# Four chunks in one weighing instruction: the attentions with several heads of a graph network

## The chip, the cores and the metric

One Trainium2 chip, one of its cores. The metric is the device time of one execution in microseconds (us). A run has an uncertainty of about 0.1%: three executions of the kernel before lie between 3646.95 and 3651.25.

## The reference

Input are 3125 nodes of 256 features and 50000 edges (sorted by destination), each with a type. Four layers follow, each added to the nodes' features: two graph convolutions with attention (GAT), a network of four experts whose gate is a GAT of its own, an attention over typed relations, and a network of eight experts. What matters here is the GAT, cut:

```python
def _gat_conv(x, src, dst, W, a_src, a_dst, b, heads, out_c):
    h = (x @ W).reshape(n, heads, out_c)
    s = jnp.einsum('nhc,hc->nh', h, a_src)
    d = jnp.einsum('nhc,hc->nh', h, a_dst)
    e = leaky_relu(s[src] + d[dst], 0.2)
    e = jnp.exp(e - segment_max(e, dst)[dst])
    alpha = e / (segment_sum(e, dst)[dst] + 1e-16)
    msg = h[src] * alpha[:, :, None]
    return segment_sum(msg, dst).reshape(n, heads * out_c) + b
```

It runs three times: with 8 heads of 32 columns (first convolution), with 1 head of 256 columns (second convolution), and with 4 heads of 4 columns over 32768 edges and 2048 nodes (the gate of the first network).

## The kernel before

**Layout.** Edges are sorted by tiles of 128 destination nodes and cut into chunks of 128 edges, each chunk of one tile: 416 chunks for the convolutions, 288 for the gate. Four chunks (`QUAD`, `K` in the code) are a quad, 32 chunks (8 quads, `BQ`) a block: 13 blocks for the convolutions, 9 for the gate. `fused_attention` (line 2279) works on all of it and is called for each of the three attentions; its tiles have the names `c_a_` (both convolutions) and `t_a_` (the gate's) in the profile.

**What becomes of a chunk.** GpSimd gathers the features and scores of its 128 source nodes with one indirect DMA (line 2514) into `rows`, which holds 16 quads, so two blocks; a gather waits only until TensorE has summed the quad 16 before. VectorE makes a marker `onehotT` (which edge belongs to which node, line 2381) per quad, with which TensorE spreads the destinations' scores (`expand`, line 2623). Per block there is a softmax (`softmax`, lines 2407 to 2458): VectorE waits for all gathers of the block, adds the scores (line 2417), finds running maxima with scans and several transposes on TensorE; ScalarE forms the exponentials and writes the weights into the last columns of `rows` (line 2596). Then VectorE **weighs** the rows in place, each head's columns times its weight (`weigh`, line 2393 for several heads, 2389 for one). TensorE multiplies the weighed rows by a one-hot matrix (`sum_quad`, line 2641: two matmul records per chunk), into one of four banks of PSUM (all four chunks in one bank for the gate's narrow rows), and VectorE **adds** the 273 columns of the result to the tile's sums `agg` (`add`, line 2403).

**Order.** VectorE's order is written out by hand. After the softmax of block k come the eight quads of that block; in each, chunk after chunk, the weighing of this quad's chunk and the adding of the previous quad's chunk, with the marker for the next block behind the second add where it isn't made already:

```python
for n in range(K if k else 0):
    if n in by_vector:
        weigh(before, n)
    if i:
        add(before - 1, n)
    if n == 1 and k < NB and i >= MARKS:
        mark(q)
```

An add waits for its sum (semaphore `summed`) and for the add before it (`wait_after(v, added, n)`), since two may fall on the same tile. TensorE's sum waits for its chunk's weighing (`weighed`), for the one-hot of ScalarE (`ready`) and for the add that frees its bank (`added`). GpSimd's queue holds the gathers alone, in order; SP's queue loads lane numbers and stores the markers. In the gate's attention TensorE also computes the experts' products between the quads (lines 906 and 916).

With one head (second convolution) VectorE weighs two chunks of a quad and ScalarE the other two.

Of the kernel before, what the change touches and what calls it, by code (L numbers as in the profile page):

```python
# [9 lines left out]
ALU = mybir.AluOpType  # L10
# [3 lines left out]
P = 128  # L14
# [54 lines left out]
def wait_after(eng, sem, value):  # L69

    if not (isinstance(value, int) and value <= 0):
        eng.wait_ge(sem, value)
# [2206 lines left out]
def fused_attention(nc, c, g, name, table, node_parts, heads, width, agg, tables, beside=None, aside=None, marks=None):  # L2279
# [7 lines left out]
    H, K, BC, NB = heads, QUAD, g.block, g.blocks  # L2287
# [3 lines left out]
    RQ = 2 * BQ  # L2291
# [6 lines left out]
    MARKS = 4 if beside is None else 2  # L2298
    BANKS = 4
    by_vector = (0, 1) if H == 1 else range(K)  # L2300
    parts_flat = node_parts[:, :, :, :].rearrange("p t a n -> p (t a n)")
    agg_flat = agg[:, :, :].rearrange("p t w -> p (t w)")
    reset_fwd, reset_bwd, prefix, suffix = (tables.masks[:, n, :, :] for n in range(4))
    with ExitStack() as s:
        def sb(n, shape, dt=F32):
            return s.enter_context(nc.sbuf_tensor(f"{name}_{n}", shape, dt))
# [4 lines left out]
        def sem(n):  # L2311
            return s.enter_context(nc.semaphore(f"{name}_{n}"))

        rows = sb("rows", [P, RQ, K, RW])
# [25 lines left out]
        measured, ready, weighed, scaled, summed, added, zeroed = (  # L2340
            sem(n) for n in ("measured", "ready", "weighed", "scaled", "summed", "added", "zeroed"))
# [26 lines left out]
        with nc.Block() as block:  # L2368
            @block.vector
            def _(v):  # L2370
# [13 lines left out]
                def weigh(q, k):  # L2384
                    if (q % BQ, k) == (0, 0):
                        v.wait_ge(weights_kept, q // BQ + 1)
                    mine = rows[:, q % RQ, k, :]
                    if H == 1:
                        nc.vector.tensor_scalar(mine[:, 0:width], mine[:, 0:width], mine[:, width:width + 1], None,
                                                ALU.mult).then_inc(weighed, 1)  # L2390
                    else:
                        per_head = mine[:, 0:width].rearrange("p (h n) -> p h n", h=H)
                        nc.vector.tensor_tensor(per_head, per_head, mine[:, width:width + H].unsqueeze(2)  # L2393
                                                .broadcast_to([P, H, width // H]), ALU.mult).then_inc(weighed, 1)

                def add(q, k):
                    if k == 0:
# [76 lines left out]
                for k in range(NB + 1):  # L2474
                    for i in range(BQ):
                        q, before = k * BQ + i, (k - 1) * BQ + i
                        if aside is not None:
                            aside.quad = q
# [7 lines that stand above are left out]
                            if n and aside is not None:  # L2486
                                aside.resume(aside_steps)
                        if k == 0 and i >= MARKS:
                            mark(q)
                        for n in range(6 if k == 0 and aside is not None else 0):  # L2490
                            aside.resume(aside_steps)
                        for p in pieces(k, i - 1) if i else ():
                            beside.vector(v, p)
                    for n in range(K if k else 0):
                        add(k * BQ - 1, n)
                    for p in pieces(k, BQ - 1):
                        beside.vector(v, p)
                    if k < NB:
                        softmax(k)
                    for spot in range(BQ, BQ + GAPS):  # L2500
                        for p in pieces(k, spot):
                            beside.vector(v, p)
# [105 lines left out]
            def _(pe):  # L2608
# [19 lines left out]
                def sum_quad(q):  # L2628
                    pe.wait_ge(ready, q + 1)
                    if q % BQ == 0:  # L2630
                        pe.wait_ge(weights_kept, q // BQ + 1)
                        pe.wait_ge(most_kept, q // BQ + 1)
                        pe.wait_ge(has_kept, q // BQ + 1)
                    for k in range(K):
                        n = q * K + k
                        if k in by_vector:
                            pe.wait_ge(weighed, q * len(by_vector) + k + 1)
                        else:
                            pe.wait_ge(scaled, q * (K - len(by_vector)) + k - len(by_vector) + 1)
                        wait_after(pe, added, q * K if one_bank else n + 1 - BANKS)  # L2640
                        nc.tensor.matmul(psA[:, n % BANKS, 0:RW], onehot[:, q % RING, k, :], rows[:, q % RQ, k, :],  # L2641
                                         start=True, stop=True).then_inc(summed, 1)
# [37 lines left out]
                for k in range(NB + 1):  # L2680
                    for i in range(BQ):
                        if k < NB:
                            expand(k * BQ + i)
                        if k:
                            sum_quad((k - 1) * BQ + i)
                        beside_spot(k, i)
                        if aside is not None:
                            aside.resume_due(aside_steps, k * BQ + i)
                    if k < NB:
                        turn_scores(k)  # L2690
# [13 lines left out]
def graph_attention(nc, c, g, name, x, norm, W, att_src, att_dst, bias, heads, scratch, out, h_rows, again=None,  # L2704
# [10 lines left out]
    with ExitStack() as s:  # L2715
# [38 lines left out]
        with nc.Block() as block:  # L2754
            @block.vector
            def _(v):
# [4 lines left out]
                split_parts(step, d_part, [node_parts[:, :, k, :] for k in range(PARTS)], rest[:, :, :])  # L2761
        agg = sb("agg", [P, g.slots, AW])
        fused_attention(nc, c, g, f"{name}_a", table, node_parts, H, HC, agg, tables, beside=beside, aside=aside, marks=marks)

        share = sb("share", [P, g.slots, H])
# [977 lines left out]
```

## Time and profile before

| | us |
|---|---|
| median of three runs | 3649.16 |
| lowest and highest | 3646.95, 3651.25 |
| profiled execution, its own time | 3654.86 |
| its span in the trace | 3653.0 |

A profile shows one execution. The page gives each engine's busy time; over the whole span TensorE (PE) is busy for 69%, VectorE (DVE) 61%, GpSimd (POOL) 47% and ScalarE (ACT) 35%. Other views answer what a mean over stages can't: a table by stretches (each engine's busy time in it, the number of instructions, the granted TensorE clock, where 1.00 is 2.4 GHz and 0.50 is 1.2 GHz), groups of instructions by line and shape (busy time, mean duration in ns, then the engine's idle time ahead of them and what ended it), waits (who waited for whom, in total, times, longest), and timelines (start, duration, instruction, then in brackets the idle time ahead and what ended it). A start-to-start distance can be shorter than a duration, as the end of one instruction overlaps the start of the next.

### The profile page before, as it was taken

What the parts mean: (1) busy time and instruction counts of PE and PEld (TensorE: products, weight loads), DVE (VectorE), ACT (ScalarE), POOL (GpSimd) and SP (SyncE); (2) the same over time, 40 slices, a digit from 0 to 9 for tenths busy, and PEclk for the clock granted to TensorE, in tenths of its full rate; (3) what the DMA queues carried; (4) which work ended last, traced back from release to release, by engine and by line L of the source; (5) the groups of instructions that cost most, each with busy time, mean ns of one, the idle gap of its engine ahead of it and who ended that gap; (6) DMA issues with size and microseconds to landing.
All of it is one profiled execution on the core that took longest, in us unless ns stands there. A gap on an engine that the chain in (4) does not pass through costs nothing. (4 is left out here: it accounts for less than half of the span.)

```text
span 3653.0 us, 50098 instructions
## 1 busy us (share of the span) xinstructions
PE 2534.5 (69%) x11473; PEld 1622.8 (44%) x11474; DVE 2218.2 (61%) x6246; ACT 1279.9 (35%) x3283; POOL 1732.9 (47%) x1896
## 2 busy tenths in 40 slices
PE   0455566533665652799975878888827877999998
PEld 0333344332433431566653543333315657565556
DVE  5567777757775647244435768888778878233233
ACT  0233334323554553355542210000018964323323
POOL 1277777407777760477720167777717850000000
PEclk9778778766887886699986975555559988999999
DMA  2655665414445551312241169999936764000001
GB/s 76 135 147 156 156 158 154 91 49 135 133 130 119 135 113 61 65 32 33 57 42 46 61 245 354 352 352 354 352 98 197 226 191 119 1 1 0 0 0 35
DMA packets 377324, 471.45 MB, mean 129 GB/s; under 512 B 99408, under 2 KB 315622, under 8 KB 377022
## 3 DMA queue, kind: packets, MB, share of 16 engines
q0 software_dynamic: 82944, 223.79, 23.5%
q1 hardware_dynamic: 267768, 222.00, 20.1%
q10 hardware_dynamic: 26438, 23.66, 2.0%
q8 instruction: 70, 1.15, 0.1%
q14 instruction: 104, 0.85, 0.1%
HBM read 373.50 MB, written 95.79 MB: 128 GB/s over the span
## 5 line engine op out<-in xcount | busy, mean ns | idle before, releaser
L2514 POOL DMA_INDIRECT c_a_rows<-table,g_src_col x832 | 810.5, 974 | 351.7 <-issue 235.9
L2641 PE MATMUL c_a_psA<-c_a_rows,c_a_onehot 128*128 128x273 f32 (+1 forms) x1664 | 521.1, 449 | 100.9 <-ACT c_a_rows L2573 72.8
L1099 POOL DMA_INDIRECT r_a_rows<-table,r_a_slot x416 | 394.9, 949 | 128.2 <-issue 102.4
L2403 DVE TENSOR_TENSOR c_agg<-c_agg,c_a_psA 128x273 f32 (+1 forms) x832 | 356.2, 428 | 121.4 <-PE c_a_psA L2641 85.4
L2641 PEld LDWEIGHTS c_a_psA<-c_a_rows,c_a_onehot 128*128 128x128 f32 x1664 | 320.9, 213 | 225.1 <-ACT c_a_rows L2573 124.6
L1129 PE MATMUL r_a_psE<-r_query_parts,r_a_onehotT 128*128 x1248 | 342.0, 412 | 103.3 <-DVE r_store L1064 92.1
L2514 POOL DMA_INDIRECT t_a_rows<-table,g_src_col x288 | 273.3, 949 | 228.3 <-POOLq L2754 140.8
L2563 ACT ACTIVATE c_a_onehot<-iota,g_lane_col 128x128 f32<-128x128 f32 x832 | 265.7, 390 | 307.6 <-PE c_a_psA L2641 284.0
L3596 DVE SCALAR_TENSOR_TENSOR xs<-l_e_psY,l_gate,xs 128x256 f32 (+1 forms) x200 | 83.5, 477 | 345.6 <-PE l_e_psY L3536 345.3
L3557 ACT ACTIVATE l_e_hidden<-l_e_psH,l_bias,l_scale 128x512 f32<-128x512 f32 (+1 forms) x224 | 162.8, 732 | 360.5 <-PE l_e_psH L3524 360.1
L1413 POOL TENSOR_TENSOR r_c_rows<-r_c_rows,r_store 128x256 f32<-128x256 f32 x312 | 202.4, 677 | 120.7 <-DMA r_c_rows<-spill 119.8
L1484 PE MATMUL r_c_psA<-r_c_rows,r_c_onehot 128*128 128x261 f32 x832 | 210.1, 397 | 49.2 <-POOL r_c_rows L1413 26.7
L1484 PEld LDWEIGHTS r_c_psA<-r_c_rows,r_c_onehot 128*128 128x128 f32 x832 | 151.0, 191 | 108.3 <-DVE r_sums L1508 48.4
L1129 PEld LDWEIGHTS r_a_psE<-r_query_parts,r_a_onehotT 128*128 128x128 bf16 x1248 | 121.1, 120 | 171.6 <-issue 118.0
L1354 ACT ACTIVATE r_b_val<-r_b_ps 104x512 f32<-104x512 f32 x4 | 2.4, 597 | 542.5 <-PE r_b_ps L1314 542.5
L3524 PE MATMUL l_e_psH<-l_xT,l_w 128*128 (+2 forms) x448 | 182.5, 553 | 7.2 <-PEq L3698 7.0
L3524 PE MATMUL l_e_psH<-l_e_hidden,l_w 128*128 128x512 f32 (+1 forms) x448 | 181.1, 547 | 0.0
L3536 PE MATMUL l_e_psY<-l_wo,l_e_hidden 128*128 128x256 f32 x800 | 180.7, 379 | 0.0
L2393 DVE TENSOR_TENSOR c_a_rows<-c_a_rows 128x256 f32<-128x256 f32 x416 | 170.5, 420 | 2.6 <-ACT c_a_rows L2596 1.2
L3536 PEld LDWEIGHTS l_e_psY<-l_wo,l_e_hidden 128*128 128x128 f32 x800 | 151.4, 190 | 38.3 <-issue 10.3
L916 PE MATMUL t_a_beside_psY<-f_w,t_a_beside_hidden 128*128 128x256 f32 x640 | 152.6, 389 | 9.1 <-ACT t_a_beside_hidden L925 9.1
L2654 PE MATMUL c_a_psZ<-ident,c_a_z 128*128 128x128 f32 (+1 forms) x39 | 14.1, 430 | 207.6 <-DVE c_a_z L2421 207.6
(607 smaller groups left out, 4593.6 us busy)
## 6 DMA issues: line engine op xcount, KB each, us to landing
spill<-r_a_rows SPq DMA_DIRECT2D x104, 512.0 KB
r_c_rows<-spill SPq DMA_DIRECT2D x104, 512.0 KB, 4.9
c_a_lanes<-g_lane_rows SPq DMA_DIRECT2D x104, 128.0 KB, 4.0
c_a_rows<-table,g_src_col POOLq DMA_INDIRECT x832
g_marks<-c_a_onehotT SPq DMA_DIRECT2D x104, 128.0 KB, 3.5
c_a_onehotT<-g_marks SPq DMA_DIRECT2D x104, 128.0 KB, 2.3
r_a_onehotT<-g_marks ACTq DMA_DIRECT2D x104, 128.0 KB
t_a_lanes<-g_lane_rows SPq DMA_DIRECT2D x72, 128.0 KB, 3.0
```

Source lines behind the costliest of these rows:

```text
L1099: nc.gpsimd.indirect_dma_start(out=rows[:, b, k, :], out_offset=None, in_=table[:, :], in_offset=bass.IndirectOffsetOnAxis(ap=slot[:, b, k ...
L1129: last = nc.tensor.matmul(psE[:, h, n, i * NV:(i + 1) * NV], onehotT[:, b, k, :], nodes_flat[:, bass.ds(tiles[k] * (PARTS * NV) + part * N ...
L1413: last = nc.gpsimd.tensor_tensor(per_head, per_head, store_flat[:, bass.ds((q * K + k) * W, heads)].unsqueeze(2) .broadcast_to([P, heads, ...
L1484: nc.tensor.matmul(ps[:, (K * b + k) % BANKS, 0:AW], onehot[:, b, k, :], weighted, start=True, stop=True).then_inc(summed, 1)
L2393: nc.vector.tensor_tensor(per_head, per_head, mine[:, width:width + H].unsqueeze(2) .broadcast_to([P, H, width // H]), ALU.mult).then_inc( ...
L2403: nc.vector.tensor_tensor(place, place, psA[:, n % BANKS, 0:RW], ALU.add).then_inc(added, 1)
L2514: nc.gpsimd.indirect_dma_start(out=rows[:, q % RQ, k, 0:width + H], out_offset=None, in_=table[:, :], in_offset=bass.IndirectOffsetOnAxis( ...
L2563: nc.scalar.activation(onehot[:, q % RING, k, :], c.iota[:, :], ACT.Abs, bias=g.lane[:, chunk:chunk + 1], scale=-1.0).then_inc(measured, 1)
L2641: nc.tensor.matmul(psA[:, n % BANKS, 0:RW], onehot[:, q % RING, k, :], rows[:, q % RQ, k, :], start=True, stop=True).then_inc(summed, 1)
L3524: last = nc.tensor.matmul(psA[:, banks[layer] + m, 0:tiles * P], weights[:, e, k, m * P:(m + 1) * P], src, start=(k == 0), stop=(k == inpu ...
L3536: last = nc.tensor.matmul(psB[:, e % 2, t // 2, (t % 2) * D:(t % 2 + 1) * D], bufs[-1][:, e % 2, k, t * P:(t + 1) * P], last_w[:, e, k, :] ...
L3557: nc.scalar.activation(bufs[layer][:, e % 2, m, 0:tiles * P], psA[:, banks[layer] + m, 0:tiles * P], func, bias=bias[:, e, m:m + 1], scale ...
```

## The change

For several heads the weighing of a quad becomes one instruction over its four chunks, issued where chunk 0's was. The semaphore `weighed` counts quads in place of chunks there, and all four sums of a quad wait for that one instruction. For one head nothing changes.

```diff
     by_vector = (0, 1) if H == 1 else range(K)
+    weighings = len(by_vector) if H == 1 else 1
...
                     mine = rows[:, q % RQ, k, :]
+                    if H > 1 and k:
+                        return
                     if H == 1:
...
                     else:
-                        per_head = mine[:, 0:width].rearrange("p (h n) -> p h n", h=H)
-                        nc.vector.tensor_tensor(per_head, per_head, mine[:, width:width + H].unsqueeze(2)
-                                                .broadcast_to([P, H, width // H]), ALU.mult).then_inc(weighed, 1)
+                        quad = rows[:, q % RQ, :, :]
+                        per_head = quad[:, :, 0:width].rearrange("p k (h n) -> p k h n", h=H)
+                        nc.vector.tensor_tensor(per_head, per_head, quad[:, :, width:width + H].unsqueeze(3)
+                                                .broadcast_to([P, K, H, width // H]), ALU.mult).then_inc(weighed, 1)
...
                         if k in by_vector:
-                            pe.wait_ge(weighed, q * len(by_vector) + k + 1)
+                            pe.wait_ge(weighed, q * weighings + min(k, weighings - 1) + 1)
```

## Rows read from the trace of the kernel before

**Rows 1.** The stretch table: the first attention, the network's attention, two stretches of weighed sums.

```profile
core 0: us, PE busy (x) PEld busy (x) DVE busy (x) ACT busy (x) POOL busy (x), PEclk, DMA share, GB/s
...
209.00:735.00 526.00, 324.79 (x1323) 210.51 (x1324) 403.87 (x1151) 203.88 (x537) 370.83 (x375) 0.79 0.57 143
...
1550.00:1945.00 395.00, 345.63 (x1744) 246.95 (x1743) 155.19 (x799) 200.33 (x454) 235.95 (x249) 0.94 0.25 38
...
421.00:443.00 22.00, 18.21 (x85) 11.96 (x83) 20.02 (x58) 14.26 (x39) 16.82 (x18) 1.00 0.59 150
...
1040.00:1062.00 22.00, 15.15 (x75) 9.93 (x74) 17.12 (x64) 16.63 (x44) 16.52 (x19) 1.00 0.53 148
```

**Rows 2.** The waits of VectorE (200 to 740 us) and GpSimd (150 to 760 us).

```profile
engine line waited for: us in total, times, longest us
DVE c_a_z L2417 <- DMA c_a_rows<-table,g_src_col: 59.0, 12, 10.7
...
POOL c_a_rows L2514 <- PE c_a_psA L2641: 8.2, 27, 0.3
```

**Rows 3.** Groups of instructions by form, 200 to 740 us.

```profile
line engine op names shapes xcount | busy us, mean ns | idle before us <-releasers
L2514 POOL DMA_INDIRECT c_a_rows<-table,g_src_col x382 | 377.6, 989 | 116.4 <-issue 108.2 <-PE c_a_psA L2641 8.2
...
L2393 DVE TENSOR_TENSOR c_a_rows<-c_a_rows 128x256 f32<-128x256 f32 x416 | 170.5, 420 | 2.6 <-ACT c_a_rows L2596 1.2
...
L2381 DVE TENSOR_SCALAR c_a_onehotT<-c_a_lanes,number 128x512 bf16<-128x512 bf16 x96 | 31.9, 353 | 3.0 <-DVE c_a_rows L2458 3.0
```

**Rows 4.** The timeline of VectorE, one block of the first attention.

```profile
start us, us, engine line op out<-in xcount [idle before <-releaser]
...
406.41 0.58 DVE L2417 TENSOR_TENSOR c_a_z<-c_a_rows,c_a_psE 128x256 f32<-128x256 f32 x1 [4.75 <-DMA c_a_rows<-table,g_src_col]
...
416.59 1.77 DVE L2393 TENSOR_TENSOR c_a_rows<-c_a_rows 128x256 f32<-128x256 f32 x5
...
426.39 0.42 DVE L2393 TENSOR_TENSOR c_a_rows<-c_a_rows 128x256 f32<-128x256 f32 x1
426.73 0.43 DVE L2403 TENSOR_TENSOR c_agg<-c_agg,c_a_psA 128x273 f32 x1
427.07 0.42 DVE L2393 TENSOR_TENSOR c_a_rows<-c_a_rows 128x256 f32<-128x256 f32 x1
...
427.76 0.42 DVE L2393 TENSOR_TENSOR c_a_rows<-c_a_rows 128x256 f32<-128x256 f32 x1
...
442.18 0.44 DVE L2403 TENSOR_TENSOR c_agg<-c_agg,c_a_psA 128x273 f32 x1 [0.21 <-PE c_a_psA L2641]
442.82 0.44 DVE L2403 TENSOR_TENSOR c_agg<-c_agg,c_a_psA 128x273 f32 x1 [0.21 <-DVE c_agg L2403]
448.04 0.58 DVE L2417 TENSOR_TENSOR c_a_z<-c_a_rows,c_a_psE 128x256 f32<-128x256 f32 x1 [4.77 <-DMA c_a_rows<-table,g_src_col]
```

**Rows 5.** The timeline of GpSimd in the same block.

```profile
425.27 0.94 POOL L2514 DMA_INDIRECT c_a_rows<-table,g_src_col  x1 [0.30 <-PE c_a_psA L2641]
426.52 1.11 POOL L2514 DMA_INDIRECT c_a_rows<-table,g_src_col  x1 [0.30 <-issue]
427.93 1.06 POOL L2514 DMA_INDIRECT c_a_rows<-table,g_src_col  x1 [0.30 <-issue]
```

**Rows 6.** The first attention's gathers, line 2514.

```profile
engine op xcount: duration ns min/median/max, first and last start us, forms
L2514 POOL DMA_INDIRECT c_a_rows<-table,g_src_col x416: 942/949/1887, 157.3 to 692.9; - x139
```

**Rows 7.** The instructions of tile c_share, 700 to 760 us (as rows 6).

```profile
L2789 DVE TENSOR_TENSOR c_agg<-c_agg,c_share x1: 3359/3359/3359, 753.6 to 753.6; 128x3072 f32<-128x3072 f32 x1
```

**Rows 8.** The timeline of VectorE in the last block (as rows 4).

```profile
711.78 1.77 DVE L2393 TENSOR_TENSOR c_a_rows<-c_a_rows 128x256 f32<-128x256 f32 x5 [1.05 <-ACT c_a_rows L2596]
...
736.80 0.44 DVE L2403 TENSOR_TENSOR c_agg<-c_agg,c_a_psA 128x273 f32 x1 [0.21 <-DVE c_agg L2403]
```

**Rows 9.** Groups of instructions by form, 1540 to 1950 us (as rows 3).

```profile
L2393 DVE TENSOR_TENSOR t_a_rows<-t_a_rows 128x16 f32<-128x16 f32 x288 | 46.0, 170 | 3.2 <-ACT t_a_rows L2596 2.8 <-issue 0.4
```

**Rows 10.** The timeline of VectorE, end of the network's attention (as rows 4).

```profile
1919.91 0.18 DVE L2403 TENSOR_TENSOR t_agg<-t_agg,t_a_psA 128x25 f32 x1
...
1940.92 0.18 DVE L2403 TENSOR_TENSOR t_agg<-t_agg,t_a_psA 128x25 f32 x1 [0.21 <-DVE t_agg L2403]
```

**Rows 11.** The timeline of TensorE in the same stretch.

```profile
1920.24 1.88 PE L2641 MATMUL t_a_psA<-t_a_rows,t_a_onehot 128*128 128x25 f32 x8 [1.66 <-DVE t_a_rows L2393]
```

## Prediction

> **What bounds the kernel now.** The stretch table comes first. The change touches two stages: the first convolution's attention (eight heads, 209 to 735 us) and the network's attention (four heads, 1550 to 1945 us); the second convolution has one head and keeps its code. In the first stage no engine is full: VectorE is busy 404 of 526 us, GpSimd 371 [rows 1]. The waits say who is waited for: VectorE sits 59.0 us ahead of the softmax for gathers to land, while GpSimd waits for TensorE's sums only 8.2 us over 27 times, 0.3 us each, which is its ordinary gap between two gathers [rows 2, 5]. So the gathers set the pace, and VectorE has slack. The timeline shows it per block of 32 chunks: softmaxes start at 406.41 and 448.04, 41.63 apart; the weighs begin at 416.59, the last add ends at 443.26, and then VectorE idles 4.77 us until the gathers land [rows 4]. A gather that meets nothing takes 0.94 to 0.95 us and the next starts 0.30 later [rows 5, 6], a cycle of 1.25 us, so 32 of them take 40.1 us. The mean of 989 ns in the busy stretch [rows 3] is 0.04 above that free length: 382 x 0.04 = 15.3 us, or 1.3 us a block. 40.1 + 1.3 = 41.4 us is the period. So what matters is what lengthens a gather.
>
> **What lengthens a gather.** Two timelines side by side tell it. The gather at 425.27 takes 0.94. The next, at 426.52, takes 1.11 and ends at 427.63, which is 0.82 after the end of the weigh that runs from 426.39 to 426.81. The one at 427.93 ends at 428.99, 0.81 after the weigh of 427.76 to 428.18 [rows 4, 5]. A free gather ends 0.95 after its start; so each needs something 0.13 after its start, and where a weigh runs then, it gets it when that weigh ends. The Trainium skill, "SBUF — State Buffer", section "SBUF: two separate sides", has a rule that speaks against this change: VectorE and GpSimd share one pair of ports, which a VectorE instruction with two SBUF inputs holds exclusively, for its whole length, against GpSimd work that reads SBUF. These rows agree with that for a weigh of 0.42 us; none shows it for a longer one.
>
> **The change, part by part.**
> 1. *The instruction in the first attention.* It removes 416 weighs of 128x256 at 0.420 us and adds 104 of 128x1024. No row has that size; the nearest are 0.420 for 256 and 3.359 for 3072, the latter the same kind of product (a weight spread over a head's columns) [rows 3, 7]. On the line between them 1024 columns take 0.420 + 768 x 1.044 ns = 1.22 us. The bounds: 1.12, a third of the 3072 row, and 4 x 0.42 = 1.68 if nothing were saved (by part 4 the time would then be some 3742; the 3072 row, at 1.09 ns a column, speaks against it, so the range stops at 1.28); I take 1.22, between two rows of the same engine. A quad's weighing falls from 1.68 to 1.22, 104 x 0.46 = 48 us less VectorE work. The Trainium skill, "VectorE: DVE Perf Modes", section on the TRN2 errata, says that an instruction's fixed part is paid once by a large tile and again by each of many small ones. By that rule alone the change would bring these 48 us. The rows above say that VectorE does not set the stage's pace, the gathers do.
>
> 2. *The order on VectorE.* Now weigh and add alternate: 426.39, 426.73, 427.07, so 0.68 per chunk and 2.72 per quad [rows 4]. Each add waits for the one before it. Where no weigh stands between them, at a block's end, they come 0.65 apart (0.44 and then 0.21 idle for the earlier add) [rows 4]. So a weigh between two adds costs only 0.03; it fills a gap. Taken out, the gap stays. New quad: weigh until the first add 1.22 - 0.08 = 1.14 (the add at 426.73 starts 0.08 ahead of the weigh's end), three gaps between adds 3 x 0.65 = 1.95, last add to the next weigh 0.34: 3.43 us against 2.72, or some 3.0 in quads that also build a marker (0.26 more, estimated from its 0.353 [rows 3] less the overlap; after the change it fits into a gap). So the VectorE work that is saved lengthens the quad.
>
> 3. *The wait.* TensorE's first sum of a block now waits for 1.22 instead of 0.42 us of weighing; behind it in TensorE's queue stand the spreading of the next quad and all later sums, and the adds wait for them. The other three waits of a quad are met at once. I put it at 0.8 us per block. With it the weighing stretch grows from 26.7 us [rows 4] to about 29.1: two weighs, the first quad's sums and adds up to the third weigh at about 5.9 (estimate), six quads of 3.43, four adds of 0.65. Together with 10.2 us from the softmax's start to the weighs this is 39.3 us, still under the gathers' 40.1, so in the middle of the stage it costs nothing by itself. If gathers were free it would cost up to 2.4 us a block.
>
> 4. *The gathers.* This is the term that counts. Let a weigh end and free a held gather at 0. The next needs come at 1.25 and 2.50. The next weigh runs from 3.43 - 1.22 = 2.21 to 3.43. The first need passes, the second falls 0.29 into the weigh and waits until 3.43: 0.93 us, and the pattern starts anew, two gathers per quad where 2.75 went before. Holds 0.26 to 0.30 into a weigh are in the rows (426.65, 428.06) [rows 4, 5]. Of a block's eight weighs five repeat that: 4.65. The first meets a gather at any phase, 0.6 on average; the second follows at once, and the freed gather's successor passes it; the third, after a longer pause while TensorE is at its lower clock, I put at 0.5. Together 5.8 us in place of 1.3: 4.5 more a block. Twelve blocks have gathers under their neighbour's weighs: 12 x 4.5 = 54 us. Bounds: none held, -1.3 a block; each of eight weighs holding one gather for its whole 1.22, 9.8 us, +8.5 a block.
>
> 5. *The last block* has no gathers beside it, and VectorE's own stretch counts: 711.78 to 737.24, 25.5 us [rows 8], becomes about 29.2: +3.7.
>
> 6. *TensorE* keeps its work. Between 421 and 443 us it ran at full clock (1.00, 2.4 GHz), busy 18.2 of 22; the second convolution kept 1.00 with 15.2 of 22 [rows 1]. At 3.43 a quad the share falls about to the latter, so I count no change of clock. At the lower level (1.2 GHz) its sums would set the quad; I hold the sum within the same bounds.
>
> 7. *The network's attention.* 288 weighs of 0.170 [rows 9] become 72 of about 0.22 (48 columns more at 1.04 ns). Here TensorE waits for the fourth add: add until 1920.09, sum at 1920.24, and adds without weighs between them keep their 0.39 distance (0.18 and 0.21 idle) [rows 10, 11]. The weighs lie in those gaps or ahead of a wait; about 0.05 us at each of nine block starts, under 0.5 us in all. I count 0; were that cover gone, 9 x 8 x 0.05 = 3.6 us.
>
> Sum: 54 + 3.7 = 58 us. The profiled execution's own time is 3654.86 us, 5.7 above the median of 3649.16 (its span is 3653.0); 3654.9 + 58 = 3713 in its terms, **3707** in the median's.
>
> **Rivals.**
> - *A, the forecast*: gathers lock to the long weighs. For it: the held gathers end 0.81 to 0.82 after a weigh's end. 3707; chance 0.64.
> - *B, they slip*: were the quad over some 0.3 us longer than 3.43 (an add behind a marker late, TensorE slow), the second need would fall ahead of the weigh, and only about every other weigh would hold. 0.6 + 0.5 + 2.5 x 0.93 = 3.4 a block, 2.1 more; 25 + 3.7: 3678. Chance 0.17.
> - *C, faster*: the weigh of four chunks does not hold the gathers (the hold belongs to the dense succession of small weighs). Then the 15.3 us go and 3.7 come: 3638. It decides where a gather that starts inside a long weigh keeps 0.95. More than that can't come, since 32 free gathers take 40.1 us a block. Chance 0.06. The rule of the Trainium skill's errata section, quoted in part 1, points this way; no run here shows it for the stage's time.
> - *D, same*: stretching follows the weighs' total time, which falls from 32 x 0.42 to 8 x 1.22, by a quarter: 12 x -0.35 + 3.7, 3649. Chance 0.05.
> - *E, worse*: a gather held by the first weigh of a block is caught by the second too; one gather took 1.887 us [rows 6], longer than one weigh can make it. 12 x 1.2 more: 3721. Chance 0.08.
>
> **The numbers.** A and B and E are slower, 0.89; D same, 0.05; C faster, 0.06, where 0.2% (7 us) is about what this kernel's measurement can tell from no change. The range runs from B less the spread of its count (3672) to E plus 5 us for a weigh of 1.28 (3726), and leaves out C and D.
>
> **What would show it.** Right: 104 weighs of about 1.22; adds 0.65 apart inside quads; gathers of 1.8 to 1.9 us, whose mean rises from 989 to about 1130 ns; softmaxes 46 us apart; VectorE's wait for gathers at least 59 us still; the four-head stage as long as before. Wrong: gathers of 0.95 beside long weighs (C), a period of 41 us (D), a quad cycle above 3.7 (B), or VectorE no longer waiting for gathers at all.

## The result, and the profile after

The changed kernel takes **3701.53 us** (median of 4 runs, 3697.73 to 3704.33) against 3648.05 us (4 runs, 3643.21 to 3651.25) for the kernel before beside it: ratio 1.0149, interval 1.0136 to 1.0161, so 53.5 us slower. The forecast was 3707 us in a range of 3672 to 3726, rival A. The profiled execution lasted 3701.81 us with a span of 3699.9. Lines have moved by four: the weigh is L2397, the gather L2518, the add L2407, the softmax's first step L2421, TensorE's sum L2645.

The stretch table of the kernel after, with the columns of [rows 1]: first the attention with eight heads (now 209 to 786 us), then the network's with four.

```profile
209.00:786.00 577.00, 331.24 (x1317) 211.71 (x1318) 394.92 (x836) 203.96 (x537) 420.95 (x375) 0.77 0.53 131
...
1600.00:1995.00 395.00, 348.24 (x1752) 248.53 (x1750) 140.64 (x579) 200.40 (x454) 238.01 (x252) 0.95 0.25 38
```

The first stretch is taken 51 us longer here than in [rows 1]. In it VectorE is busy 9 us less, and GpSimd 50 us more with the same 375 instructions. In the four-head stretch, 395 us long in both tables, the busy times hardly differ, but for VectorE's. The groups by form, 200 to 800 us, name what grew (columns as in [rows 3]):

```profile
L2518 POOL DMA_INDIRECT c_a_rows<-table,g_src_col x382 | 427.7, 1120 | 116.4 <-issue 114.5 <-PE c_a_psA L2645 1.8
...
L2407 DVE TENSOR_TENSOR c_agg<-c_agg,c_a_psA 128x273 f32 x416 | 182.3, 438 | 79.6 <-PE c_a_psA L2645 50.1 <-DVE c_agg L2407 28.8 <-issue 0.6
...
L2397 DVE TENSOR_TENSOR c_a_rows<-c_a_rows 128x1024 f32<-128x1024 f32 x104 | 125.7, 1219 | 2.8 <-ACT c_a_rows L2600 1.6
```

The weighs cost 44.8 us less than in [rows 3] (170.5 to 125.7). The 382 gathers cost 50.1 us more (377.6 to 427.7; mean 989 to 1120 ns). And the adds now have 79.6 us of idle time ahead of them, where the same row of the kernel before (200 to 740 us) had 33.6:

```profile
L2403 DVE TENSOR_TENSOR c_agg<-c_agg,c_a_psA 128x273 f32 x416 | 180.8, 435 | 33.6 <-PE c_a_psA L2641 18.8 <-DVE c_agg L2403 6.9 <-issue 1.3
```

So what the weighs saved came back as gaps ahead of the adds, 46.0 us. VectorE's busy time as an engine fell by only 9 us, since the small weighs had overlapped with the adds beside them (a weigh of 0.42 and an add of 0.43 took 0.68 together). Who is waited for, in the waits of VectorE, 200 to 795 us (59.0 in [rows 2]):

```profile
DVE c_a_z L2421 <- DMA c_a_rows<-table,g_src_col: 72.8, 12, 11.0
```

VectorE finishes earlier relative to its gathers and waits longer for them. One block in the timeline of VectorE (columns as in [rows 4]):

```profile
471.46 0.58 DVE L2421 TENSOR_TENSOR c_a_z<-c_a_rows,c_a_psE 128x256 f32<-128x256 f32 x1 [6.38 <-DMA c_a_rows<-table,g_src_col]
...
481.99 2.36 DVE L2397 TENSOR_TENSOR c_a_rows<-c_a_rows 128x1024 f32<-128x1024 f32 x2 [0.21 <-ACT c_a_rows L2600]
...
487.95 1.22 DVE L2397 TENSOR_TENSOR c_a_rows<-c_a_rows 128x1024 f32<-128x1024 f32 x1
489.09 0.43 DVE L2407 TENSOR_TENSOR c_agg<-c_agg,c_a_psA 128x273 f32 x1
489.73 0.44 DVE L2407 TENSOR_TENSOR c_agg<-c_agg,c_a_psA 128x273 f32 x1 [0.21 <-PE c_a_psA L2645]
...
491.39 1.22 DVE L2397 TENSOR_TENSOR c_a_rows<-c_a_rows 128x1024 f32<-128x1024 f32 x1
...
494.83 1.22 DVE L2397 TENSOR_TENSOR c_a_rows<-c_a_rows 128x1024 f32<-128x1024 f32 x1
...
511.63 0.44 DVE L2407 TENSOR_TENSOR c_agg<-c_agg,c_a_psA 128x273 f32 x1 [0.21 <-DVE c_agg L2407]
...
517.10 0.58 DVE L2421 TENSOR_TENSOR c_a_z<-c_a_rows,c_a_psE 128x256 f32<-128x256 f32 x1 [5.04 <-DMA c_a_rows<-table,g_src_col]
```

And GpSimd beside it:

```profile
488.08 1.90 POOL L2518 DMA_INDIRECT c_a_rows<-table,g_src_col  x1 [0.30 <-issue]
490.29 0.94 POOL L2518 DMA_INDIRECT c_a_rows<-table,g_src_col  x1 [0.30 <-issue]
491.54 1.88 POOL L2518 DMA_INDIRECT c_a_rows<-table,g_src_col  x1 [0.30 <-issue]
493.72 0.94 POOL L2518 DMA_INDIRECT c_a_rows<-table,g_src_col  x1 [0.30 <-issue]
494.97 1.89 POOL L2518 DMA_INDIRECT c_a_rows<-table,g_src_col  x1 [0.30 <-issue]
```

The softmaxes are 45.64 us apart, against 41.63 in [rows 4]. Weighs start 3.44 us apart. Every second gather takes 1.88 to 1.90 us. The weigh of 487.95 ends at 489.17 and the gather of 488.08 at 489.98; the weigh of 491.39 ends at 492.61 and the gather of 491.54 at 493.42: 0.81 us after the weigh's end both times, as behind the short weighs of [rows 4, 5]. What a gather needs at that point no view shows. In the whole stage 58 of the 382 gathers take between 1.85 and 1.95 us. The end of the stage, in the same view:

```profile
760.87 2.36 DVE L2397 TENSOR_TENSOR c_a_rows<-c_a_rows 128x1024 f32<-128x1024 f32 x2 [1.08 <-ACT c_a_rows L2600]
...
789.71 0.44 DVE L2407 TENSOR_TENSOR c_agg<-c_agg,c_a_psA 128x273 f32 x1 [0.21 <-DVE c_agg L2407]
```

The last add ends at 790.15, where it ended at 737.24 before [rows 8], 52.9 us later. The sum nearly closes: 50.1 us of longer gathers and 3.8 of a longer last block (29.3 against 25.5) are 53.9. The two profiled executions are only 46.9 us apart as wholes (3654.86 and 3701.81; the first lay 5.7 above its median): a stretch from 3017 us on in the kernel before, which the change doesn't touch, took some 5 us longer in that execution.

### The profile page after: what moved, and what is told of

Its sections match the earlier page's. It is cut to its first block and busy times, and to the rows that moved or that the text cites. A ratio compares the mean times of both kernels' runs of the same rounds, so it can differ in the third digit from the quotient of the medians.

```text
span 3699.9 us, 49570 instructions
## 1 busy us (share of the span) xinstructions
PE 2541.0 (69%) x11473; PEld 1621.4 (44%) x11474; DVE 2194.2 (59%) x5718; ACT 1280.5 (35%) x3283; POOL 1782.6 (48%) x1896
## 5 line engine op out<-in xcount | busy, mean ns | idle before, releaser
L2518 POOL DMA_INDIRECT c_a_rows<-table,g_src_col x832 | 860.1, 1034 | 351.9 <-issue 242.2
L2645 PE MATMUL c_a_psA<-c_a_rows,c_a_onehot 128*128 128x273 f32 (+1 forms) x1664 | 536.5, 459 | 121.7 <-ACT c_a_rows L2577 70.8
L2407 DVE TENSOR_TENSOR c_agg<-c_agg,c_a_psA 128x273 f32 (+1 forms) x832 | 357.3, 429 | 168.8 <-PE c_a_psA L2645 119.5
L2645 PEld LDWEIGHTS c_a_psA<-c_a_rows,c_a_onehot 128*128 128x128 f32 x1664 | 326.1, 218 | 254.5 <-ACT c_a_rows L2577 122.4
L2518 POOL DMA_INDIRECT t_a_rows<-table,g_src_col x288 | 272.7, 947 | 229.3 <-POOLq L2758 141.8
L2627 PE MATMUL c_a_psE<-c_node_parts,c_a_onehotT 128*128 x832 | 92.0, 187 | 103.3 <-DVE c_a_onehotT L2382 76.9
```

The costliest lines, as they stand in the source:

```text
L2407: nc.vector.tensor_tensor(place, place, psA[:, n % BANKS, 0:RW], ALU.add).then_inc(added, 1)
L2518: nc.gpsimd.indirect_dma_start(out=rows[:, q % RQ, k, 0:width + H], out_offset=None, in_=table[:, :], in_offset=bass.IndirectOffsetOnAxis( ...
```

## The experiments

The theory: a weigh with both inputs in SBUF holds back a gather that needs something while it runs, and the quad's length of 3.44 us makes nearly every long weigh meet one. The rivals: the longer wait of TensorE and VectorE's longer chain set the pace themselves; or the length of the instruction, wherever its inputs lie; or the network's attention has a share. Each kernel was measured beside the kernel before, whose medians in the three sets lie between 3648.05 and 3648.56, so that times of different sets can be compared.

**Which attention.** Two kernels make the change in one attention alone and keep a weigh per chunk in the other. *first_only*:

```diff
+    by_four = H == 8
-    weighings = len(by_vector) if H == 1 else 1
+    weighings = 1 if by_four else len(by_vector)
...
-                    if H > 1 and k:
+                    if by_four and k:
                         return
...
```

> Four chunks per weigh in the eight-head attention alone; the four-head attention weighs chunk by chunk as before. If the whole cost comes from the first attention: within 4 us of the changed kernel, about 3700. If the four-head attention shares in it: clearly under that, by as much as its share.

Measured: 3705.21 us (3701.97 to 3707.64), ratio 1.0151, interval 1.0136 to 1.0167. *gate_only* is the same with `by_four = H == 4`, the network's attention alone:

> Four chunks per weigh in the four-head attention alone; the eight-head attention as before. If the first attention carries the whole cost: within 4 us of the kernel before, about 3648. If VectorE's 33 us less busy time there counted: up to 30 us faster; if the later first sum of each block counted: some us slower.

Measured: 3647.65 us, ratio 0.9992, interval 0.9982 to 1.0002. So the loss comes from the eight heads, and the four heads give or take nothing that can be told.

**More VectorE work, another quad length.** *copy_added* gives VectorE a copy of 128x256 from PSUM into an unused tile, behind the fourth add in seven of a block's eight quads. The weighs stay, and so does what is computed.

```diff
...
                             if i:
                                 add(before - 1, n)
+                                if H == 8 and n == 3:
+                                    nc.vector.tensor_copy(spare[:, :], psW[:, 0:256])
```

> The changed kernel with one copy of 128x256 from PSUM more per quad on VectorE, behind the quad's fourth add (its result is not used). It makes VectorE's quad about 0.31 us longer, 3.44 to 3.75. Holding theory: the second gather after a weigh now asks ahead of the next weigh and passes, three gathers go in a quad in place of two, gathers of 1.87 us nearly vanish, softmaxes come 41.6 to 42.5 us apart instead of 45.5, and the kernel gets faster although VectorE has some 40 us more to do: 3655 to 3670. Rival, that VectorE's own longer quad makes the loss: slower, 8 x 0.31 x 13 = 32 us more, about 3733.

Measured: 3655.35 us (10 runs, 3646.95 to 3660.51), ratio 1.0019, interval 1.0010 to 1.0029. Against the changed kernel that is 46 us faster with 38 us more work on VectorE, in the groups by form, 200 to 800 us:

```profile
L2521 POOL DMA_INDIRECT c_a_rows<-table,g_src_col x382 | 371.4, 972 | 116.4 <-issue 112.4 <-PE c_a_psA L2648 4.0
...
L2490 DVE COPY c_a_spare<-c_a_psW 128x256 f32<-128x256 f32 x91 | 38.1, 418 | 0.0
```

The gathers are back at 972 ns beside the same 104 weighs. The timelines show why, VectorE first (copies and weighs), then GpSimd:

```profile
511.61 1.22 DVE L2398 TENSOR_TENSOR c_a_rows<-c_a_rows 128x1024 f32<-128x1024 f32 x1
...
515.04 0.42 DVE L2490 COPY c_a_spare<-c_a_psW 128x256 f32<-128x256 f32 x1
515.38 1.22 DVE L2398 TENSOR_TENSOR c_a_rows<-c_a_rows 128x1024 f32<-128x1024 f32 x1
```

```profile
511.43 0.95 POOL L2521 DMA_INDIRECT c_a_rows<-table,g_src_col  x1 [0.30 <-issue]
512.68 0.96 POOL L2521 DMA_INDIRECT c_a_rows<-table,g_src_col  x1 [0.30 <-issue]
513.95 0.95 POOL L2521 DMA_INDIRECT c_a_rows<-table,g_src_col  x1 [0.30 <-issue]
515.20 0.95 POOL L2521 DMA_INDIRECT c_a_rows<-table,g_src_col  x1 [0.30 <-issue]
```

The quad is 3.77 us, which is three gather cycles of 1.25 and 0.02. The gather of 511.43 has its need at 511.56, before the weigh of 511.61; the next has it at 512.81, 0.02 before that weigh ends at 512.83, and is held for just that; the third meets no weigh. The pattern is a lock again, three gathers to a quad, and it costs 0.02 us a quad where the lock at 3.44 costs 0.94. VectorE no longer waits for gathers here (no idle time ahead of the softmax of 491.46): its own chain has become the bound, which would explain that this kernel isn't as fast as the one before.

*copy_small* copies 128x128 instead, for a quad in between.

```diff
...
+                                    nc.vector.tensor_copy(spare[:, 0:128], psW[:, 0:128])
```

> As copy_added, with a copy of half the size (128x128), some 0.2 us more per quad, so a quad of about 3.64 us. The second gather after a weigh then asks about 0.1 us ahead of the point from which a weigh holds and passes, the next ones come 0.1 us later each quad and are caught again after one or two quads. Holding theory: every second or third weigh holds a gather, softmaxes come 43 to 44 us apart, 3668 to 3690, between copy_added (3655) and the changed kernel (3701). Rival, that any copy behind the adds helps by itself, for example by giving GpSimd a free stretch: about 3655 again.

Measured: 3677.42 us (3671.64 to 3680.45), ratio 1.0074, interval 1.0057 to 1.0091; mean of the gathers 1044 ns. The timelines of VectorE (the weighs) and of GpSimd:

```profile
438.15 1.21 DVE L2398 TENSOR_TENSOR c_a_rows<-c_a_rows 128x1024 f32<-128x1024 f32 x1
...
441.78 1.22 DVE L2398 TENSOR_TENSOR c_a_rows<-c_a_rows 128x1024 f32<-128x1024 f32 x1
...
445.42 1.22 DVE L2398 TENSOR_TENSOR c_a_rows<-c_a_rows 128x1024 f32<-128x1024 f32 x1
```

```profile
438.23 1.95 POOL L2521 DMA_INDIRECT c_a_rows<-table,g_src_col  x1 [0.30 <-issue]
440.49 0.95 POOL L2521 DMA_INDIRECT c_a_rows<-table,g_src_col  x1 [0.30 <-issue]
441.74 0.95 POOL L2521 DMA_INDIRECT c_a_rows<-table,g_src_col  x1 [0.31 <-issue]
...
445.50 1.95 POOL L2521 DMA_INDIRECT c_a_rows<-table,g_src_col  x1 [0.30 <-issue]
```

At 3.64 us a quad about every second weigh holds a gather. The weigh of 441.78 lets one pass whose need (441.87) falls 0.09 into it; that of 445.42 catches the one whose need falls 0.21 into it, until its end. So one and the same weigh costs 0.94 us, half of about 1.0, or nothing, by the phase that the quad's length gives. This is rival B's pattern made on purpose.

**The hold itself.** *four_psum* keeps the changed kernel's instruction, its size and its place, and reads the eight heads' weights where TensorE left them, in PSUM, instead of their copy in the rows.

```diff
-                        nc.vector.tensor_tensor(per_head, per_head, quad[:, :, width:width + H].unsqueeze(3)
+                        weights = quad[:, :, width:width + H]
+                        if H == 8:
+                            n = q % BQ * K
+                            weights = psW[:, 0:H * BC].rearrange("p (h c) -> p c h", h=H)[:, n:n + K, :]
+                        nc.vector.tensor_tensor(per_head, per_head, weights.unsqueeze(3)
```

> The changed kernel, but in the eight-head attention the weigh reads its weights from PSUM, where the transposition left them, instead of from the copy in SBUF. One SBUF input is left, as in the adds, which held no gather in the trace before. Holding theory: gathers take 0.95 throughout, softmaxes come 40.1 us apart, 12 x 1.3 = 15 us under the kernel before in the middle and about 4 over it in the last block: 3637, faster than both kernels. Rival, that the long quad makes the loss: no change from 3701, or a little slower.

Measured: 3644.49 us (10 runs, 3639.25 to 3647.17), ratio 0.9986, interval 0.9976 to 0.9995: 57 us faster than the changed kernel. The groups by form:

```profile
L2522 POOL DMA_INDIRECT c_a_rows<-table,g_src_col x383 | 365.0, 953 | 116.8 <-issue 109.2 <-PE c_a_psA L2649 7.6
...
L2401 DVE TENSOR_TENSOR c_a_rows<-c_a_rows,c_a_psW 128x1024 f32<-128x1024 f32 x104 | 125.3, 1216 | 3.0 <-ACT c_a_rows L2604 2.6
```

And its timelines, a weigh and then the gather that needs something 0.26 us into it:

```profile
422.13 1.21 DVE L2401 TENSOR_TENSOR c_a_rows<-c_a_rows,c_a_psW 128x1024 f32<-128x1024 f32 x1
...
425.56 1.22 DVE L2401 TENSOR_TENSOR c_a_rows<-c_a_rows,c_a_psW 128x1024 f32<-128x1024 f32 x1
```

```profile
422.26 0.94 POOL L2522 DMA_INDIRECT c_a_rows<-table,g_src_col  x1 [0.30 <-issue]
```

The weigh takes the same 1.22 us, the quad the same 3.43, the adds wait as long for TensorE's sums (50.9 us in all, 50.1 in the changed kernel), and the gather at the very offset that gave 1.90 in the changed kernel takes 0.94. The mean is 953 ns, within 0.01 us of a free gather. So the instruction's length, TensorE's wait and the longer quad, which are all still there, are not what cost the most: it is where the weigh finds its weights. What the larger weigh costs without the hold shows beside *one_psum* below.

Is it that two inputs lie in SBUF, or that the weights lie in the rows, into which the gathers write? This trace has an answer. A step of the softmax (L2429 here) reads the tile `c_a_z` twice and doesn't touch the rows. The gather that starts beside it ends 0.81 us after that step's end, so it is held as by a weigh:

```profile
444.73 0.43 DVE L2429 SCALAR_TENSOR_TENSOR c_a_z<-c_a_z 128x256 f32<-128x256 f32 x1 [0.15 <-DVE c_a_z L2425]
```

```profile
444.80 1.17 POOL L2522 DMA_INDIRECT c_a_rows<-table,g_src_col  x1 [0.30 <-issue]
```

A count over the first attention in all nine traces says the same. It takes the gathers whose need falls at least 0.18 us into an instruction of VectorE and at least 0.04 us before its end. Beside weighs with both inputs in SBUF 445 of 445 are held; beside weighs that read PSUM none of 143; beside adds (one input in SBUF, one in PSUM) none of 446. Beside the scan that reads masks and `c_a_fwd`, both in SBUF, 13 of 13 are held. So two inputs in SBUF hold a gather also where the rows have no part. With two short instructions of 0.35 us the conflict can go either way: beside the markers (which read lanes and a column of numbers) 25 of 96 gathers are held, beside the step that adds masks and carries 8 of 78, and in the other cases that instruction itself takes 0.37 to 0.42 us.

The Trainium skill, "SBUF — State Buffer", section "SBUF: two separate sides", names two SBUF inputs as a condition under which a VectorE instruction shuts out GpSimd work that reads SBUF; this pair of runs agrees (1120 against 953 ns). The expectation of 3637 was too low: with 3.43 a quad VectorE's own chain takes nearly a block's whole period (the softmax of 443.08 waits only 0.57 us for its gathers), and softmaxes come 40.05 to 40.80 us apart where 40.1 was expected. The rest of the miss is not explained.

**One size in between.** *pairs* weighs two chunks at a time in the first attention.

```diff
-    weighings = len(by_vector) if H == 1 else 1
+    weighings = len(by_vector) if H == 1 else 2 if H == 8 else 1
+    per = K // weighings
...
-                    if H > 1 and k:
+                    if H > 1 and k % per:
...
-                        quad = rows[:, q % RQ, :, :]
+                        quad = rows[:, q % RQ, k:k + per, :]
...
```

> The eight-head attention weighs two chunks at a time (128x512, about 0.69 us); the four-head attention four. Holding theory: a half quad of weigh, add, add is 0.60 + 0.65 + 0.35 = 1.60 us, in which one gather of 1.25 fits and waits up to 0.35, some 1.2 us more per block than before and the last block 2 to 3 us longer: 3660 to 3675, between the two kernels. Rival, that only a weigh much longer than a gather's cycle does harm: 3648 to 3652. Rival, that the sum of the fixed parts counts: faster than 3648.

Measured: 3670.44 us (3667.93 to 3672.40), ratio 1.0059, interval 1.0042 to 1.0075. Its groups:

```profile
L2519 POOL DMA_INDIRECT c_a_rows<-table,g_src_col x382 | 395.1, 1034 | 116.4 <-issue 111.8 <-PE c_a_psA L2646 4.6
...
L2398 DVE TENSOR_TENSOR c_a_rows<-c_a_rows 128x512 f32<-128x512 f32 x208 | 140.8, 687 | 2.6 <-ACT c_a_rows L2601 1.1
```

The weighs' sum falls from 170.5 to 140.8 and on to 125.7 us as they grow from one chunk to two and four, while the gathers' mean goes 989, 1034, 1120 ns and the time 3648, 3670, 3702. Rival D, in which the stretching follows the weighs' total time, has the order the wrong way round.

**A version that beats both.** *one_psum* is the kernel before, a weigh per chunk, with the weights read from PSUM.

```diff
+                        weights = mine[:, width:width + H]
+                        if H == 8:
+                            n = q % BQ * K + k
+                            weights = psW[:, 0:H * BC].rearrange("p (h c) -> p c h", h=H)[:, n, :]
-                        nc.vector.tensor_tensor(per_head, per_head, mine[:, width:width + H].unsqueeze(2)
+                        nc.vector.tensor_tensor(per_head, per_head, weights.unsqueeze(2)
```

> The kernel before (one chunk per weigh) with the weights read from PSUM in the eight-head attention. Holding theory: the 1.3 us per block of lengthened gathers go, 12 x 1.3 = 15 us, and the last block stays as short as before: 3633. Rival, that gathers are lengthened by something else: 3648 or slower, by 0.02 us for each of 416 weighs where they are on the path.

Measured: 3638.11 us (7 runs, 3634.14 to 3640.48), ratio 0.9969, interval 0.9958 to 0.9980: 10.4 us faster than the kernel before, 63 faster than the changed one. Its groups:

```profile
L2518 POOL DMA_INDIRECT c_a_rows<-table,g_src_col x383 | 364.5, 952 | 116.8 <-issue 110.7 <-PE c_a_psA L2645 6.1
...
L2397 DVE TENSOR_TENSOR c_a_rows<-c_a_rows,c_a_psW 128x256 f32<-128x256 f32 x416 | 167.9, 414 | 2.7 <-ACT c_a_rows L2600 1.6
```

The kernel before paid 13 us to the hold (377.6 against 364.5), and most of it comes off the time: 10.4 us, where 15 were expected. Reading PSUM makes the weigh no slower (414 against 420 ns). With the small weighs the chain of VectorE stays short (3.44 us of waiting for gathers ahead of the softmax of 441.62), so the free gathers, 40.30 us a block (softmaxes of 401.32 and 441.62), set the pace. The two kernels with weights in PSUM also give the price of the merge without the hold: 3644.49 against 3638.11, so 6.4 us. Of the 53.5 us of the change some 47 therefore come by way of the hold.

## Why the prediction was right

By its own steps; the forecast difference was 58 us, the measured one 53.5.

1. *The instruction*: right. 1.219 us against 1.22; the weighs' durations sum to 44.8 us less, against 48. But "48 us less VectorE work" is such a sum: the engine's busy time fell by 9 us, since the small weighs ran half hidden beside the adds, as step 2 has it. The rule of the Trainium skill, "VectorE: DVE Perf Modes", section on the TRN2 errata, agrees with these rows for the instructions (1.219 us in place of four of 0.420), and says nothing of a stage that another engine paces.
2. *The order*: right. Adds 0.65 apart (489.09 to 489.73 is 0.64), most quads 3.43 to 3.44 against 3.43. Markers fit into a gap, as put.
3. *The wait*: right. The third weigh comes 5.96 us after the first in the block shown (481.99 and 487.95), against 5.9. The stretch from the first weigh to the last add's end took 30.1 us (481.99 to 512.07) against 29.1; 0.55 of that is the slow quad of point 6. It cost nothing by itself in the middle of the stage, as said: ahead of every softmax but the first VectorE still waits 4.98 us or more for gathers.
4. *The gathers*: right in mechanism, 0.3 us a block too high. The gathers grew by 50.1 us over 382, 4.2 a block against 4.5; mean 1120 ns against 1130. The pattern of five locked weighs a block held: they hold 0.85 us each in the mean of twelve blocks, against 0.93. Part of the close agreement is luck: the block's first weigh held 0.36 us in the mean where 0.6 was put, and the third 0.83 where 0.5 was put. And of the 58 gathers of 1.85 to 1.95 us, 52 belong to the five weighs for which 60 were counted; the other 6 are held by third weighs.
5. *The last block*: +3.8 us against 3.7.
6. *TensorE's clock*: here a step failed, at a small price. It was put as unchanged. In most of the weighing it is at the full level of 2.4 GHz, as before, but within the block shown it fell to 1.2 GHz for a while, after a stretch in which TensorE was busy 4.46 of 6.80 us. Such a fall amid the weighing comes in 7 of the 13 blocks; in the trace of the kernel before it comes in one of 13. The stretch table after (the granted clock is the third number from the end):

```profile
491.40:498.20 6.80, 4.46 (x21) 2.39 (x20) 5.75 (x12) 4.00 (x11) 5.67 (x4) 0.97 0.31 82
498.20:499.60 1.40, 1.40 (x4) 1.05 (x5) 1.40 (x3) 0.00 (x0) 1.17 (x1) 0.50 0.80 183
499.60:501.80 2.20, 2.20 (x11) 1.63 (x10) 1.40 (x4) 0.07 (x1) 1.65 (x2) 0.63 0.53 126
501.80:507.50 5.70, 4.59 (x20) 3.13 (x20) 4.98 (x10) 3.74 (x10) 4.73 (x4) 1.00 0.76 162
```

   The quad in that stretch lasted 3.98 us (weighs at 498.26 and 502.24). It did what rival B describes: it broke the lock for one turn, since the next held gather, of 503.11, took only 1.17 us. VectorE's quad was 0.55 us longer than the usual 3.43, and the gathers, which set the pace, were held 0.7 us less than in a locked quad. Six of the 60 weighs missed their gather so (held 0.23 us or less), each behind a quad of 3.79 to 3.98 us. A wait for TensorE at the lower clock lies in two of the six quads; what lengthened the others is open.
7. *The network's attention*: right. 72 weighs with a median of 0.218 us against 0.22, in the instructions of line 2397; and TensorE's sums wait for a quad's weighs and adds as before, 1.65 us against 1.66 in [rows 11].

```profile
L2397 DVE TENSOR_TENSOR t_a_rows<-t_a_rows x72: 213/218/279, 1606.3 to 1987.0; 128x64 f32<-128x64 f32 x72
```

```profile
1969.63 1.87 PE L2645 MATMUL t_a_psA<-t_a_rows,t_a_onehot 128*128 128x25 f32 x8 [1.65 <-DVE t_a_rows L2397]
```

   The stage's adds span 386.7 us against 386.9 before, and *gate_only* finds no difference.

Of the rivals, B happens in single quads and can be made with a copy; C is refuted by the gathers of 1.9 us; D by *pairs*; E, in which a gather is caught by two weighs, isn't seen in the changed kernel: its longest gather, 1.988 us at 365.74, ends 0.82 us after the end of the one weigh that holds it (365.69, 1.22 us). The gather of 1.887 us that E started from was caught by several of five weighs in a row, at the stage's start in the kernel before [rows 6].

## What to carry to other kernels

Ask of a longer VectorE instruction not only what it saves on its engine but what it shuts out while it runs: in this kernel one input moved from SBUF to PSUM was worth 57 us with the long weigh and 10 with the short one, and the larger size by itself cost 6. Where two engines run in loops of fixed lengths, work out the phase in which they meet: a quad of 3.44, 3.64 or 3.77 us against a gather every 1.25 us cost 0.94 us nearly every time, 1.0 about every second time, or 0.02. And look at what filled the gaps between dependent instructions before merging the fillers: what came off the weighs' durations (44.8 us) went into the adds' waits (46.0).

## What the runs showed that was not expected

- **More work, less time**: 38 us of useless copies made the changed kernel 46 us faster.
- **The hold has an open start.** With the need put 0.13 us after a gather's start, an estimate from [rows 5], a need 0.18 us or more after a weigh's recorded start was held in every case counted above (0.21 for 445.50 in *copy_small*); one 0.09 after was not. In *copy_added* a need 0.16 after the start was not held either, and here the weigh gave way, 1.28 us instead of 1.22. VectorE's and GpSimd's timelines of that place:

```profile
465.74 1.28 DVE L2398 TENSOR_TENSOR c_a_rows<-c_a_rows 128x1024 f32<-128x1024 f32 x1
```

```profile
465.77 0.95 POOL L2521 DMA_INDIRECT c_a_rows<-table,g_src_col  x1 [0.30 <-issue]
```

- **It is lopsided.** The section of "SBUF — State Buffer" in the Trainium skill cited above says that whichever of the two starts first has the ports for its whole instruction. For the gathers' side these runs differ: weighs start inside gathers of 0.95 us all the time, and the longest of 104 weighs in *copy_added* takes 1.291 us against a median of 1.216. A gather costs a weigh less than 0.1 us; a weigh of 1.22 us costs a gather up to 1.04 (the gather of 1.988 us).
- **The kernel before was paying too**: *one_psum* takes 10.4 us off it by the place of the weights alone. Whether the network's attention or the second convolution would gain by the same wasn't tried.
